# Two head groups share the output bank, its copy, transposes and normalization; the last keys' weighted sum becomes three float32r products

## The chip, the cores and the metric

The kernel runs on one core of one Trainium2 chip. The metric is the device time of an execution in microseconds (us), taken as the median of several runs. Engines are named as in the profile: PE is TensorE (matrix products and transposes), ACT is ScalarE, DVE is VectorE, POOL is GpSimd, SP is the engine that issues most DMAs.

## The reference

The reference is one transformer layer on 4 batches of 512 tokens of width 128: cross attention with 16 heads of 8 on a context of 154 rows, then a mixture of 16 experts with the two best per token, plus a shared expert. Cut to what matters here:

```python
q, k, v = (heads of) layernorm(x) @ Wq.T + bq, ctx @ Wk.T + bk, ctx @ Wv.T + bv
scores = einsum('bhqd,bhkd->bhqk', q, k) / sqrt(8)
scores = where(mask == 0, -inf, scores)
out = einsum('bhqk,bhkd->bhqd', softmax(scores), v)
x = x + out.reshape(4, 512, 128) @ Wo.T + bo
x = x + experts(layernorm(x)) + shared_expert(layernorm(x))
```

## The kernel before

The program is written by hand for each engine: every engine runs its own instruction list in order, and waits on counters that other engines raise (`reach` and `wait_ge`; a wait holds everything behind it on that engine).

**Attention.** The work is cut into 16 units: 4 batches b of 4 groups g of 4 heads each; a unit is written (b,g), and m or 4b + g is its running number. The 154 keys of a head are cut into its first 128 and its last 26. A unit computes five score tiles of 128 x 512 (`scores`, t = 0 to 4): t = 0 holds the last keys of all four heads, 32 rows each, t = 1 to 4 the first 128 keys of one head each. `exponent` on ACT turns each into weights `pf` (five buffers). `weighted` sums them on PE into the one output bank O_: t = 0 is one float32 product of 128 rows and 128 columns with `vl` (L1246), which opens the bank; t = 1 to 4 are four products of 32 columns with `vx`, side by side (L1250). A head has 32 columns there, 8 of values, one of ones that gives the sum of the weights, the rest zero.

After a unit ACT copies the bank to `o_s` (`outputs`, L1027), PE transposes it in four pieces into bank T_ (`turn_out`, L1264), DVE takes the reciprocal of the sums and multiplies (`normalize`, L605 and L607) into `on`. After the four units of a batch `on` is transposed (`turn_batch`), copied by ACT (`turned_outputs`), and projected (`project`). Bank T_ serves all these, and also the transposes of normalized rows (`turn_block` in batch 0, `turn_normed` later).

**Order around the change.** PE works ahead: in unit (b,g) it issues scores 2 to 4 of this unit and, in between, `keys` and `queries` of the unit after the next and the rows of scores from which DVE takes the maxima of the next unit (`score_rows`, L1206 and L1208; `row_max`, L595). It then turns the maxima (`turn_max`), does `weighted` t = 0, `turn_out` of the unit before, scores 0 and 1 of the next unit, and `weighted` t = 1 to 4. The products of `keys` and `queries` are float32r products of operands split into a high and a low part (`split_mm`, L1152 to L1154). Score tile t = 1 and 2 begin with a product that adds the mask (L1234), t = 0 has none.

ACT in a unit: exponents 0 and 1, the key copy `k_hi`, `outputs` of the unit before, exponents 2 and 3, the query copy `q_hi` (L1002), the copy of the maxima into the queries `q_max_rows` (L1008), exponent 4. In batch 0 `norm_rows` (L976, four instructions) normalizes the rows of the next batch: before exponent 2 in (0,1), after exponent 4 in (0,1) and (0,2). In (b,2), b of 1 or more, `copy_rows` follows exponent 4. The score bank alternates between two, so scores n waits for the exponent of n - 2: scores t = 1 of the next unit waits for exponent 4 of this one.

POOL in a unit: `key_stacks` of the unit after the next (L823, L828, L832; they wait for DVE's `key_stack`), `values` of the next unit (L846, L848: they fill `vx` and `vl`), the low part of the next context in g = 1, the reciprocal deviation of the batch before (`batch_inverse_std`, L862 and L864) in g = 1; and `send`, indirect DMAs that scatter rows to the experts' slots: four at the end of (2,3), four at the end of (3,0), eight at the end of (3,3). DVE's `batch_norm` (L406) in (b,1) waits for the reciprocal deviation; behind it in DVE's list stand the next unit's row maxima. Two DMAs that add bias rows are issued by POOL, in (0,3) and (1,1). Before the units POOL splits the shared expert's weights (L856, L858).

**After attention** PE runs the shared expert (`first`, `second`) in one unbroken list into which the last `turn_out`, `turn_batch`, `project` and the routing of the last batch are set, then the 47 tiles of the experts.

Of the kernel before, what the change touches and what calls it, by code (L numbers as in the profile page):

```python
# [25 lines left out]
P = 128  # L26
# [9 lines left out]
QT = S // P  # L36
# [92 lines left out]
def build(nc, x, ctx_t, wq, wk, wv, wo, mask_q, mask_k, bias_cols, bv_rows, bo_rows, bs_rows, wg,  # L129
          w_shared, w_up, w_down, consts, out):  # L130
    stack = ExitStack()
    with stack:
# [58 lines left out]
        vx, vl = sa("vx", [P, NH, 32]), sa("vl", [P, NG, HG, 32])  # L191
# [17 lines left out]
        rinv = sa("rinv", [P, QT, HG])  # L209
# [21 lines left out]
        def key_bank(b, m):  # L231
# [13 lines left out]
         ey_mm, yo_done, out_done, stored, ld_wk, ld_wq, ld_xr, ld_cr, ld_wr, pool_cleared, bias_done, wlo_done, scaled, routing_set, wk_split, biased, w_kept, y_summed, ld_d, ln_eps, half_set, kl_picked, bo_added, q_half, qs_half, mpad_done, q_first) = (sem(n) for n in (  # L245
# [7 lines left out]
            "gate_mm lin_mm esilu_done eh_done ey_mm yo_done out_done stored ld_wk ld_wq ld_xr ld_cr ld_wr pool_cleared bias_done wlo_done scaled routing_set wk_split biased w_kept y_summed ld_d ln_eps half_set kl_picked bo_added q_half qs_half mpad_done q_first").split())  # L253
# [103 lines left out]
        def _(dve):  # L357
# [271 lines left out]
            def batch(b):  # L629
                last = b == B - 1  # L630
                for g in range(NG):
# [37 lines left out]
                    if g or b:  # L669
                        normalize(b, g - 1)  # L670
# [146 lines left out]
        def _(pool):  # L817
# [23 lines left out]
            def values(b, m):  # L841
# [85 lines left out]
            pool.memset(vl[:, :, :, :], 0.0).then_inc(pool_cleared, 1)  # L927
# [5 lines left out]
            pool.memset(vx[:, :, DK:DK + 1], 1.0)  # L933
            pool.tensor_copy(vl[:, :, :, DK:DK + 1], cst[:, C_QUAD:C_QUAD + HG].unsqueeze(1).unsqueeze(3).to_broadcast([P, NG, HG, 1])).then_inc(cleared, 1)
# [20 lines left out]
        def _(act):  # L955
# [54 lines left out]
            def exponent(b, g, t):  # L1010
# [3 lines left out]
                reach(act, pv_mm, b, 20, n + 1 - RP)  # L1014
                act.activation(pf[:, n % RP, :], ps[:, ST_ + n % 2, :], ACT.Exp, scale=DK ** -0.5).then_inc(exp_done, 1)  # L1015
# [8 lines left out]
            def outputs(b, g):  # L1024
                reach(act, pv_mm, b, 20, 5 * g + 5)
                reach(act, ot_mm, b, 4, g)
# [7 lines left out]
            def batch(b):  # L1034
                last = b == B - 1
                for g in range(NG):
# [7 lines left out]
                    if g or b:  # L1044
# [104 lines left out]
        def _(pe):  # L1149
# [6 lines left out]
            def turn_block(c):  # L1156
                pe.wait_ge(xn_done, c + 1)
                if c >= 2:
                    pe.wait_ge(on_done, c - 1)
# [94 lines left out]
            def turn_out(b, m):  # L1254
                reach(pe, os_done, b, 4, m + 1)
                reach(pe, on_done, b, 4, m)
                if m % 4 == 0:
# [366 lines left out]
```

## Time and profile before

| | before |
|---|---|
| median of 3 runs | 286.8 us (286.78 to 287.54) |
| span of the profiled execution | 285.2 us |
| PE busy | 260.6 us (91%) |
| DVE busy | 205.1 us (72%) |
| ACT busy | 149.6 us (52%) |
| POOL busy | 147.4 us (52%) |

The profiled execution has a span of 285.2 us from its first to its last instruction; the time of a run also holds what lies around the span. Times of rows are in us from the start of the span, means in ns. A busy share is an average over all stages; it tells how much an engine does, not what it waits for.

### The profile page before, as it was taken

Reading aid. Unit: us, or ns where it says so; the run is one execution under the profiler, and the core shown is the slowest. Engines: PE = TensorE matmul, PEld = TensorE weight load, DVE = VectorE, ACT = ScalarE, POOL = GpSimd, SP = SyncE. Lnnn points to the kernel's source line nnn. Section 1 sums busy time; section 2 is a strip of 40 time slices with the busy share of each in tenths; the row PEclk is TensorE's granted clock in tenths of the full one; section 3 lists DMA queues with packets and bytes.
Section 4 is the critical chain, followed back from the end, with each engine's and each line's share of the span. In section 5 each row is a group of like instructions: output and inputs, shape, how many; then the busy total and the mean of one; then the engine's idle time right before and its main releaser. Section 6 shows DMA issues by size and latency. Waiting matters only on the chain.

```text
span 285.2 us, 5905 instructions
## 1 busy us (share of the span) xinstructions
PE 260.6 (91%) x1741; PEld 199.8 (70%) x1753; DVE 205.1 (72%) x724; ACT 149.6 (52%) x316; POOL 147.4 (52%) x244
## 2 busy tenths in 40 slices
PE   7889899999899998999998989999999999999930
PEld 7754556556565665665645568898999999999920
DVE  2888566676857878878786598954377877887782
ACT  2545787665666657665665644313155545555500
POOL 3485725665334433458740744673046666666660
PEclk9999999999999999999999999999999999999985
DMA  6999980939893000001100110117846959788366
GB/s 199 385 359 396 404 328 3 110 40 116 239 391 144 1 2 0 0 3 37 39 2 0 47 32 19 58 47 213 236 122 208 296 161 280 259 227 267 72 244 221
DMA packets 28494, 44.25 MB, mean 155 GB/s; under 512 B 2752, under 2 KB 16064, under 8 KB 28464
## 3 DMA queue, kind: packets, MB, share of 16 engines
q1 hardware_dynamic: 21808, 36.57, 38.5%
q0 software_dynamic: 6656, 7.31, 11.9%
q8 instruction: 15, 0.25, 0.3%
q14 instruction: 15, 0.12, 0.1%
HBM read 27.05 MB, written 14.73 MB: 146 GB/s over the span
## 4 chain that ended last, share of the span: by engine, by line
PE 79%; DVE 10%; DMA 4%; issue 3%; ACT 2%; POOL 2%; POOLq 0%; DVEq 0%; SPq 0%; ACTq 0%
PE ps L1490 7%; PE ps L1496 7%; PE ps L1507 7%; PE ps L1208 7%; PE ps L1236 7%; PE ps L1250 6%; PE ps L1419 5%; PE ps L1246 4%; DVE mpad L595 4%; PE ps L1152 4%; PE ps L1206 4%; PE ps L1154 4%; PE ps L1153 4%; PE ps L1220 3%; PE ps L1264 2%
## 5 line engine op out<-in xcount | busy, mean ns | idle before, releaser
L595 DVE TENSOR_REDUCE mpad<-ps 128x2 f32<-128x312 f32 x128 | 55.7, 476 | 23.7 <-PE ps L1208 23.2
L950 POOL DMA_INDIRECT result_rows<-yo,dest x47 | 45.1, 959 | 36.1 <-DVE yo L797 35.5
L823 POOL TENSOR_SCALAR ks<-k_stack,cst 128x160 fp32r<-128x160 f32 x64 | 30.0, 483 | 52.7 <-DVE k_stack L567 52.6
L1015 ACT ACTIVATE pf<-ps 128x512 f32<-128x512 f32 x80 | 46.3, 598 | 14.0 <-PE ps L1250 10.7
L877 POOL DMA_INDIRECT slot_rows<-xr,slot x32 | 31.3, 979 | 22.8 <-issue 22.1
L1208 PE MATMUL ps<-ks,qs 96*128 96x312 f32 x128 | 40.9, 381 | 0.7 <-DVE mpad L595 0.4
L1236 PE MATMUL ps<-qs,ks 128*128 128x512 f32 x64 | 32.9, 517 | 0.5 <-ACT pf L1015 0.5
L1139 ACT ACTIVATE e_s<-ps,wu 128x128 f32<-128x128 f32 x62 | 19.4, 364 | 21.8 <-PE ps L1490 21.8
L1507 PE MATMUL ps<-wd,e_h 128*128 (+1 forms) x188 | 28.6, 276 | 0.6 <-DVE yo L797 0.6
L1208 PEld LDWEIGHTS ps<-ks,qs 96*128 96x128 f32 x128 | 24.1, 193 | 5.5 <-issue 2.9
L1507 PEld LDWEIGHTS ps<-wd,e_h 128*128 128x128 f32 x188 | 24.7, 192 | 0.8 <-issue 0.8
L785 DVE SCALAR_TENSOR_TENSOR e_h<-ps,wu,e_s 128x128 f32<-128x128 f32 x62 | 19.0, 346 | 8.4 <-PE ps L1496 7.7
L1206 PE MATMUL ps<-mq_b,identb 128*128 128x312 bf16 x64 | 19.1, 305 | 4.4 <-DVE mpad L595 3.8
L1206 PEld LDWEIGHTS ps<-mq_b,identb 128*128 128x128 bf16 x64 | 6.1, 96 | 23.1 <-issue 20.1
L1002 ACT ACTIVATE q_part<-ps,mbq,cst 128x512 fp32r<-128x512 f32 x15 | 11.7, 778 | 20.0 <-PE ps L1154 20.0
L1106 ACT ACTIVATE f_s<-ps,vec 128x512 f32<-128x512 f32 x16 | 11.0, 688 | 18.0 <-PE ps L1154 18.0
L1490 PE MATMUL ps<-x_t,wu 128*128 128x128 f32 x124 | 18.9, 275 | 0.0
L1496 PE MATMUL ps<-x_t,wu 128*128 128x128 f32 x124 | 18.9, 275 | 0.0
L1250 PE MATMUL ps<-pf,vx 128*32 128x512 f32 x128 | 17.0, 605 | 0.0
L1246 PE MATMUL ps<-pf,vl 128*128 128x512 f32 x32 | 16.4, 593 | 0.0
L1496 PEld LDWEIGHTS ps<-x_t,wu 128*128 128x128 f32 x124 | 16.3, 192 | 0.0
L1490 PEld LDWEIGHTS ps<-x_t,wu 128*128 128x128 f32 x124 | 16.3, 192 | 0.0
(195 smaller groups left out, 593.3 us busy)
## 6 DMA issues: line engine op xcount, KB each, us to landing
wu<-w_biased SPq DMA_DIRECT2D x31, 322.0 KB, 4.7
wr<-w_up SPq DMA_DIRECT2D x1, 5152.0 KB, 25.3
w_biased<-wr SPq DMA_DIRECT2D x1, 5152.0 KB, 16.7
slot_rows<-zero SPq DMA_DIRECT2D x1, 3120.0 KB, 27.3
xg<-slot_rows SPq DMA_DIRECT2D x12, 260.0 KB
wd<-w_down SPq DMA_DIRECT2D x1, 2048.0 KB, 12.3
xo<-result_rows SPq DMA_DIRECT2D x3, 512.0 KB, 5.0
xs<-bor POOLq DMA_DIRECT2D x1, 1024.0 KB, 11.3
```

What stands on the lines that cost most here:

```text
L595: dve.tensor_reduce(mpad[:, m % 2, step // 2 * 2 + i, 96 + 2 * a:98 + 2 * a], ps[:, KS_ + i, 0:2 * SKM].rearrange("p (c k) -> p c k", c=2) ...
L823: pool.tensor_scalar(ks[:, HG * (m % 4) + j, :], k_stack[:, m % 2, :], cst[:, C_SELM + j:C_SELM + j + 1], cst[:, C_SELO + j:C_SELO + j + 1 ...
L877: pool.indirect_dma_start(out=slot_dram[:, :], out_offset=bass.IndirectOffsetOnAxis(ap=slot[:, k, t:t + 1], axis=0), in_=xr[k][:, t, :], i ...
L950: pool.indirect_dma_start(out=result_dram[:, :], out_offset=bass.IndirectOffsetOnAxis(ap=dest[:, n:n + 1], axis=0), in_=yo[:, n % RO, :], ...
L1015: act.activation(pf[:, n % RP, :], ps[:, ST_ + n % 2, :], ACT.Exp, scale=DK ** -0.5).then_inc(exp_done, 1)
L1206: pe.matmul(o, identb[:, :], mq_b[:, q:q + 1, :].to_broadcast([P, 2, SKM]), start=True, stop=False, skip_group_check=True)
L1208: pe.matmul(o, qs[0:96, m % 4, P * q:P * q + P], ks[0:96, h:h + 2, 0:SKM], start=False, stop=True, skip_group_check=True).then_inc(smax_mm, 1)
L1236: pe.matmul(o, lhs, qs[:, g, :], start=t == 0, stop=True, skip_group_check=True).then_inc(st_mm, 1)
L1250: last = pe.matmul(ps[32 * j:32 * j + 32, O_, :], vx[:, HG * g + j, :], pf[:, n % RP, :], start=False, stop=True, skip_group_check=True)
L1490: last = pe.matmul(ps[:, A_ + n % 2, P * c:P * c + P], weights[:, P * c:P * c + P], rows, start=True, stop=True)
L1496: last = pe.matmul(ps[:, B_ + n % 2, P * c:P * c + P], weights[:, H + P * c:H + P * c + P], rows, start=True, stop=True)
L1507: last = pe.matmul(o, e_h[:, n % RH, P * c:P * c + P], wd[:, bass.ds(e, 1), D * c:D * c + D].rearrange("p a n -> p (a n)"), start=c == 0, ...
```

## The change

Two units, an even group and the odd one behind it, share the output bank. Each head keeps 32 columns, of which the even group uses 0 to 8 and the odd group 16 to 24. The first product of the even group opens the bank; the odd group adds to it. So `outputs`, `turn_out` and `normalize` run once for two units: in (b,2) for groups 0 and 1, in (b+1,0) for groups 2 and 3, and at the end for the last two. `normalize` then works on 32 sums and 256 columns. The rows of `wo` are permuted on the host to the new order of columns.

The product of the last keys becomes three float32r products: high values with high weights, high values with low weights, low values with high weights. The high weights `p_hi` come from a second exponent of score tile 0 on ACT, written as float32r just ahead of the first. The low weights are a subtraction of 128 x 512 on POOL (`low_weights`, at the head of each unit's list there, after exponent 0), and `weighted` t = 0 waits for it. `values` on POOL writes the scaled values to `v_q`, copies them to `vl_hi` and subtracts to get `vl_lo`. Some waits for bank T_ follow the new order. The diff, without the declarations of counters:

```diff
-        vx, vl = sa("vx", [P, NH, 32]), sa("vl", [P, NG, HG, 32])
+        vx, v_q = sa("vx", [P, NH, 32]), sa("v_q", [P, HG, DK])
+        vl_hi, vl_lo = sa("vl_hi", [P, NG, HG, 32], F32R), sa("vl_lo", [P, NG, HG, 32], F32R)
+        p_hi, p_lo = sa("p_hi", [P, S], F32R), sa("p_lo", [P, S], F32R)
...
             def normalize(b, m):
-                reach(dve, ot_mm, b, 4, m + 1)
-                if m % 4 == 0:
+                reach(dve, ot_mm, b, 2, m // 2 + 1)
+                if m % 4 == 1:
                     reach(dve, ont_mm, b, 1, m // 4)
-                o = ps[:, T_, :].rearrange("p (q j c) -> p q j c", q=QT, j=HG)
+                o = ps[:, T_, :].rearrange("p (q k c) -> p q k c", q=QT, c=16)
                 dve.reciprocal(rinv[:, :, :], o[:, :, :, DK]).then_inc(rinv_done, 1)
-                reach(dve, rinv_done, b, 4, m + 1)
-                dve.tensor_tensor(on[:, :, 32 * (m % 4):32 * (m % 4) + 32].rearrange("p q (j d) -> p q j d", d=DK),
-                                  o[:, :, :, 0:DK], rinv[:, :, :].unsqueeze(3).to_broadcast([P, QT, HG, DK]),
+                reach(dve, rinv_done, b, 2, m // 2 + 1)
+                cols = slice(64 * (m % 4 // 2), 64 * (m % 4 // 2) + 64)
+                dve.tensor_tensor(on[:, :, cols].rearrange("p q (k d) -> p q k d", d=DK), o[:, :, :, 0:DK],
+                                  rinv[:, :, :].unsqueeze(3).to_broadcast([P, QT, 2 * HG, DK]),
                                   ALU.mult).then_inc(on_done, 1)
...
-                    if g or b:
+                    if g == 2 or g == 0 and b:
                         normalize(b, g - 1)
...
+                at = slice(16 * (m % 2), 16 * (m % 2) + DK)
-                pool.tensor_copy(vx[:, HG * (m % 4):HG * (m % 4) + HG, 0:DK],
+                pool.tensor_copy(vx[:, HG * (m % 4):HG * (m % 4) + HG, at],
                                  v_all[:, 0, cols].rearrange("p (h d) -> p h d", d=DK)).then_inc(vx_done, 1)
-                pool.tensor_tensor(vl[:, m % 4, :, 0:DK],
-                                   v_all[:, 1, cols].rearrange("p (j d) -> p j d", d=DK),
+                reach(pool, vl_done, b, 4, m)
+                pool.tensor_tensor(v_q[:, :, :], v_all[:, 1, cols].rearrange("p (j d) -> p j d", d=DK),
                                    cst[:, C_QUAD:C_QUAD + HG].unsqueeze(2).to_broadcast([P, HG, DK]),
-                                   ALU.mult).then_inc(vl_done, 1)
+                                   ALU.mult).then_inc(vq_done, 1)
+                reach(pool, vq_done, b, 4, m + 1)
+                pool.tensor_copy(vl_hi[:, m % 4, :, at], v_q[:, :, :]).then_inc(vh_done, 1)
+                reach(pool, vh_done, b, 4, m + 1)
+                pool.tensor_tensor(vl_lo[:, m % 4, :, at], v_q[:, :, :], vl_hi[:, m % 4, :, at].bitcast(F32),
+                                   ALU.subtract).then_inc(vl_done, 1)
+
+            def low_weights(b, m):
+
+                reach(pool, exp_done, b, 20, 5 * m + 1)
+                pool.tensor_tensor(p_lo[:, :], pf[:, 0, :], p_hi[:, :].bitcast(F32), ALU.subtract).then_inc(p_low_done, 1)
...
                 for g in range(NG):
+                    low_weights(b, g)
...
+                if t == 0:
+                    act.activation(p_hi[:, :], ps[:, ST_ + n % 2, :], ACT.Exp, scale=DK ** -0.5)
                 act.activation(pf[:, n % RP, :], ps[:, ST_ + n % 2, :], ACT.Exp, scale=DK ** -0.5).then_inc(exp_done, 1)
...
-                    if g or b:
+                    if g == 2 or g == 0 and b:
                         outputs(b, g - 1)
...
             def weighted(b, m, t):
-                reach(pe, exp_done, b, 20, 5 * m + (1, 5, 5, 5, 5)[t])
                 if t == 0:
-                    reach(pe, os_done, b, 4, m)
+                    reach(pe, p_low_done, b, 4, m + 1)
+                else:
+                    reach(pe, exp_done, b, 20, 5 * m + 5)
+                if t == 0:
+                    if m % 2 == 0:
+                        reach(pe, os_done, b, 2, m // 2)
                     reach(pe, vx_done, b, 4, m + 1)
                     reach(pe, vl_done, b, 4, m + 1)
-                    last = pe.matmul(ps[:, O_, :], vl[:, g, :, :], pf[:, n % RP, :], start=True, stop=False,
-                                     skip_group_check=True)
+                    for i, (v, p) in enumerate(((vl_hi, p_hi), (vl_hi, p_lo), (vl_lo, p_hi))):
+                        last = pe.matmul(ps[:, O_, :], v[:, g, :, :], p[:, :], start=i == 0 and m % 2 == 0, stop=False,
+                                         skip_group_check=True)
...
-                    if g or b:
+                    if g == 2 or g == 0 and b:
                         turn_out(b, g - 1)
...
-        "wo": np.asarray(L0_xattn_Wo).T,
+        "wo": np.asarray(L0_xattn_Wo).T.reshape(2, 2, HG, DK, D).transpose(0, 2, 1, 3, 4).reshape(D, D),
```

## Rows read from the trace of the kernel before

**Rows 1.** Busy time by stretch, batch 1: PE, PEld, DVE, ACT, POOL, clock, DMA.

```profile
55.09:91.46 36.37, 34.89 (x201) 21.77 (x204) 24.28 (x70) 22.78 (x41) 16.05 (x36) 1.00 0.78 190
```

**Rows 2.** Costliest groups by shape: count, busy us and mean ns, idle before.

```profile
L1015 ACT ACTIVATE pf<-ps 128x512 f32<-128x512 f32 x80 | 46.3, 598 | 14.0 <-PE ps L1250 10.7 <-PE ps L1236 2.4
L858 POOL TENSOR_TENSOR w<-w_raw,w 128x512 fp32r<-128x512 f32 x2 | 2.6, 1280 | 0.2
L848 POOL TENSOR_TENSOR vl<-v_all,cst 128x32 f32<-128x32 f32 x16 | 3.8, 239 | 0.0
```

**Rows 3.** Timeline (start, length), unit (1,2) to (1,3); last two rows (3,2) to (3,3).

```profile
79.09 0.39 PE L1153 MATMUL ps<-x_lo,wq_hi 128*128 128x512 f32 x1
79.32 0.40 PE L1154 MATMUL ps<-x_hi,wq_lo 128*128 128x512 f32 x1
79.76 0.78 ACT L1002 ACTIVATE q_part<-ps,mbq,cst 128x512 fp32r<-128x512 f32 x1 [0.72 <-PE ps L1154]
80.24 1.02 PE L1246 MATMUL ps<-pf,vl 128*128 128x512 f32 x2
80.56 0.59 ACT L1008 ACTIVATE qs<-ps 32x512 fp32r<-32x512 f32 x1
81.10 0.60 PE L1264 MATMUL ps<-cst,o_s 128*128 128x128 f32 x4
81.18 0.60 ACT L1015 ACTIVATE pf<-ps 128x512 f32<-128x512 f32 x1
81.46 0.47 PE L1236 MATMUL ps<-qs,ksl 128*128 128x512 f32 x1
81.83 0.39 PE L1234 MATMUL ps<-mk_b,identb 128*128 128x512 bf16 x1
...
153.82 0.60 ACT L1015 ACTIVATE pf<-ps 128x512 f32<-128x512 f32 x1
154.54 0.39 PE L1234 MATMUL ps<-mk_b,identb 128*128 128x512 bf16 x1
```

**Rows 4.** Timeline of batch 0: exponents and the products they release, and norm_rows.

```profile
20.36 1.09 ACT L1015 ACTIVATE pf<-ps 128x512 f32<-128x512 f32 x2 [0.58 <-PE ps L1236]
21.22 0.39 PE L1234 MATMUL ps<-mk_b,identb 128*128 128x512 bf16 x1
...
31.18 0.17 DVE L377 SCALAR_TENSOR_TENSOR nmr<-mv,rstd 128x12 f32<-128x12 f32 x1 [0.66 <-POOL rstd L864]
31.56 1.64 ACT L976 ACTIVATE on_t<-xs,nmr,rstd 128x128 f32<-128x128 f32 x4
...
47.30 1.06 ACT L1015 ACTIVATE pf<-ps 128x512 f32<-128x512 f32 x2
48.10 0.58 PE L1236 MATMUL ps<-qs,ks 128*128 128x512 f32 x1
```

**Rows 5.** POOL's waits from 126.95 to 146.9, then timeline rows of unit (3,1).

```profile
POOL var L862 <- DVE mv L397: 1.5, 1, 1.5
POOL ks L823 <- DVE k_stack L567: 0.6, 2, 0.4
...
145.77 1.05 POOL L864 TENSOR_TENSOR rstd<-var,half 128x4 f32<-128x4 f32 x1
148.35 0.34 DVE L406 TENSOR_SCALAR on_t<-xs,mv,rstd 128x128 f32<-128x128 f32 x1
149.99 0.29 PE L1206 MATMUL ps<-mq_b,identb 128*128 128x312 bf16 x1 [0.87 <-DVE mpad L595]
```

**Rows 6.** Line L823 on POOL (ns min/median/max), and one timeline row of DVE.

```profile
L823 POOL TENSOR_SCALAR ks<-k_stack,cst x64: 467/478/758, 12.0 to 142.3; 128x160 fp32r<-128x160 f32 x64
...
11.98 0.47 DVE L549 TENSOR_SCALAR mq_b<-mq_raw 128x616 bf16<-128x616 int32 x1
```

**Rows 7.** Timeline of PE in the last unit (3,3).

```profile
160.10 0.64 PE L1264 MATMUL ps<-cst,o_s 128*128 128x128 f32 x4
160.66 1.07 PE L1250 MATMUL ps<-pf,vx 128*32 128x512 f32 x8
```

More of the change, by code:

```diff
@@ L208, in build @@
         o_s = sa("o_s", [P, S])
-        rinv = sa("rinv", [P, QT, HG])
+        rinv = sa("rinv", [P, QT, 2 * HG])
         on = sa("on", [P, QT, D])
@@ L244, in build @@
          x2_done, tx_mm, xgt_done, meta_done, gate_mm, lin_mm, esilu_done, eh_done,
-         ey_mm, yo_done, out_done, stored, ld_wk, ld_wq, ld_xr, ld_cr, ld_wr, pool_cleared, bias_done, wlo_done, scaled, routing_set, wk_split, biased, w_kept, y_summed, ld_d, ln_eps, half_set, kl_picked, bo_added, q_half, qs_half, mpad_done, q_first) = (sem(n) for n in (
+         ey_mm, yo_done, out_done, stored, ld_wk, ld_wq, ld_xr, ld_cr, ld_wr, pool_cleared, bias_done, wlo_done, scaled, routing_set, wk_split, biased, w_kept, y_summed, ld_d, ln_eps, half_set, kl_picked, bo_added, q_half, qs_half, mpad_done, q_first, vq_done, vh_done, p_low_done) = (sem(n) for n in (
             "ld_x ld_c ld_w ld_m ld_ctx ld_b zeroed dve_step cleared scanned "
@@ L252, in build @@
             "silu_done h_done w2_mm x2_done tx_mm xgt_done meta_done "
-            "gate_mm lin_mm esilu_done eh_done ey_mm yo_done out_done stored ld_wk ld_wq ld_xr ld_cr ld_wr pool_cleared bias_done wlo_done scaled routing_set wk_split biased w_kept y_summed ld_d ln_eps half_set kl_picked bo_added q_half qs_half mpad_done q_first").split())
+            "gate_mm lin_mm esilu_done eh_done ey_mm yo_done out_done stored ld_wk ld_wq ld_xr ld_cr ld_wr pool_cleared bias_done wlo_done scaled routing_set wk_split biased w_kept y_summed ld_d ln_eps half_set kl_picked bo_added q_half qs_half mpad_done q_first vq_done vh_done p_low_done").split())
         ld_f = [sem(f"ld_f{par}") for par in range(2)]
@@ L926, in _ @@
             pool.memset(vx[:, :, :], 0.0)
-            pool.memset(vl[:, :, :, :], 0.0).then_inc(pool_cleared, 1)
+            pool.memset(vl_hi[:, :, :, :].bitcast(F32), 0.0)
+            pool.memset(vl_lo[:, :, :, :].bitcast(F32), 0.0).then_inc(pool_cleared, 1)
             pool.wait_ge(ln_var, 1)
@@ L932, in _ @@
             pool.wait_ge(ld_c, 32)
-            pool.memset(vx[:, :, DK:DK + 1], 1.0)
-            pool.tensor_copy(vl[:, :, :, DK:DK + 1], cst[:, C_QUAD:C_QUAD + HG].unsqueeze(1).unsqueeze(3).to_broadcast([P, NG, HG, 1])).then_inc(cleared, 1)
+            pairs = vx[:, :, :].rearrange("p (a u j) c -> p a u j c", u=2, j=HG)
+            for u in range(2):
+                pool.memset(pairs[:, :, u, :, 16 * u + DK:16 * u + DK + 1], 1.0)
+            quads = cst[:, C_QUAD:C_QUAD + HG].unsqueeze(2)
+            for g in range(NG):
+                col = 16 * (g % 2) + DK
+                last = pool.tensor_copy(vl_hi[:, g, :, col:col + 1], quads)
+            last.then_inc(cleared, 1)
             key_stacks(0, 0)
@@ L1025, in outputs @@
                 reach(act, pv_mm, b, 20, 5 * g + 5)
-                reach(act, ot_mm, b, 4, g)
+                reach(act, ot_mm, b, 2, g // 2)
                 act.activation(o_s[:, :], ps[:, O_, :], ACT.Copy).then_inc(os_done, 1)
@@ L1157, in turn_block @@
                 pe.wait_ge(xn_done, c + 1)
-                if c >= 2:
-                    pe.wait_ge(on_done, c - 1)
+                if c == 2:
+                    pe.wait_ge(xlo_done, c)
+                if c == 3:
+                    pe.wait_ge(on_done, 1)
                 for q in range(QT):
@@ L1254, in turn_out @@
             def turn_out(b, m):
-                reach(pe, os_done, b, 4, m + 1)
-                reach(pe, on_done, b, 4, m)
-                if m % 4 == 0:
-                    reach(pe, x1_done, b, 1, m // 4)
+                reach(pe, os_done, b, 2, m // 2 + 1)
+                reach(pe, on_done, b, 2, m // 2)
                 if m % 4 == 1:
                     reach(pe, turned_lo, b, 1, m // 4)
-                if b == 0 and 0 <= m < QT - 1:
-                    pe.wait_ge(xlo_done, m + 2)
+                    if b == 0:
+                        pe.wait_ge(xlo_done, QT - 1)
+                elif b == 1:
+                    pe.wait_ge(xlo_done, QT)
                 for q in range(QT):
@@ L1269, in turn_normed @@
                 reach(pe, normed, b, 1, nb + 1)
-                if nb:
-                    reach(pe, on_done, b, 4, 1)
                 for q in range(QT):
@@ L1306, in turn_batch @@
             def turn_batch(b, nb):
-                reach(pe, on_done, b, 4, 4 * nb + 4)
+                reach(pe, on_done, b, 2, 2 * nb + 2)
                 for q in range(QT):
```

## The prediction

> **What bounds the kernel now.** I read the busy times by stretch first: in the attention of one batch TensorE is busy 34.89 of 36.37 us at full granted clock [rows 1], so its work looks like the price of everything. That figure doesn't say which wait ends last, so I read the timeline of TensorE and ScalarE across one unit boundary, unit (1,2) to unit (1,3) [rows 3]; I write (b,g) for batch and head group. The last product of `queries` starts at 79.32. ScalarE then runs three instructions back to back: the query copy L1002 (79.76), the row of maxima L1008 (80.56), the last exponent of the old unit (81.18, 0.60 long, so to 81.78). TensorE meanwhile does the float32 product of the last keys L1246 (80.24), `turn_out` L1264 (81.10), the first score product of the next unit (81.46), and at 81.83 the mask product L1234 of the second one. By the code that last one waits for the last exponent (`scores`, t = 1, count 5m+5), and it stands 0.05 us behind its end. So at a boundary two chains of nearly equal length end together, and ScalarE's ends last. Nothing that TensorE does between `queries` and L1234 can bring L1234 forward. The pattern repeats at all 15 boundaries; the largest distance is at the last one, 153.82 + 0.60 = 154.42 against 154.54, which is 0.12 [rows 3]. Four others show 0.09, ten show 0.05 to 0.07. With 0.05 as the hand-over, all of them together have about 0.2 us to give.
>
> **TensorE's part of the change.** The product L1246 comes as two passes and holds TensorE from 80.24 to 81.10, 0.86 us; float32r products of 512 columns follow each other at 79.32 - 79.09 = 0.23 us [rows 3], so three take 0.70: 0.16 less, in 16 units. `turn_out` occupies 81.46 - 81.10 = 0.36 us and disappears in 8 units. Summed over the boundaries that is 15 x 0.16 + 7 x 0.36 = 4.9 us, all between `queries` and L1234, where ScalarE ends last. I take 0.2 us of it, the slack above. The eighth `turn_out` that goes is in the last unit (3,3), where no next scores follow: it starts at 160.10 and the weighted sums start at 160.66 [rows 7], and nothing else holds those. That is 0.56 us by the starts and 0.36 by the rows of a boundary; I take 0.5. The 0.16 of that unit is hidden, since the `rank_rows` between waits for VectorE's choice.
>
> **ScalarE's part.** Eight output copies go and 16 exponents of 0.60 us [rows 2] come, each ahead of the one that releases `scores` t = 2 and the low weights. Where the exponents follow each other they start 0.49 apart (two take 1.09) [rows 4]. In an ordinary unit ScalarE idles behind the first exponent until the weighted sums are done, so the extra one is covered. In batch 0 it isn't:
> - Unit (0,0): the first exponent starts at 20.36. With another ahead of it, it ends at 20.36 + 0.49 + 0.60 = 21.45; with a hand-over of 0.05 the mask product now at 21.22 [rows 4] starts at 21.50: +0.28.
> - Units (0,2) and (0,3): `norm_rows`, four instructions in ScalarE's queue, end straight into the exponents. In (0,3) these start at 47.30, two in 1.06, so 0.47 apart [rows 4]. The released product would start at 47.30 + 0.47 + 0.60 + 0.05 = 48.42 against 48.06 (0.04 ahead of the row at 48.10): +0.36. Of this pattern there are two; the other gives 0.34.
> - In (0,1) an output copy no longer stands ahead of `norm_rows`, which starts at 31.56 while the scale that it needs is ready at 31.18 + 0.17 = 31.35 [rows 4]. That returns 0.21 less 0.06 of hand-over, 0.15.
>
> TensorE runs on behind these without idle, so they reach the end: 0.28 - 0.15 + 0.34 + 0.36 = 0.83 us. Bounds: nothing, and 0.98 without the return.
>
> **GpSimd's part.** Each unit adds the low weights, a subtraction of the very form of L858, 1.28 us, and to `values` a copy and a subtraction: like L848 0.24 us each [rows 2], with two waits on itself some 0.05 apiece, 0.59. Over a unit of 9 us that fits. Queued behind the low weights are `key_stacks` (waits for VectorE anyway), in (0,3) and (1,1) two bias DMAs issued by GpSimd (their readers come many units later), and the sends. The sends are where it doesn't fit. From the end of `values` at 126.95 to the end of the reciprocal deviation L864 at 145.77 + 1.05 = 146.82 GpSimd runs eight sends, two key stacks and two `values`; it waited there 1.5 us for the statistics and 0.6 us for key stacks [rows 5], the other gaps are between sends. Added are two low weights and three longer `values` (the one just ahead counts too): 2 x 1.28 + 3 x 0.59 = 4.33. Less 2.1 of waiting, the reciprocal deviation is done 2.2 us later, at 149.05. VectorE's `batch_norm` of unit (3,1), now at 148.35 [rows 5], waits for it; behind it in VectorE's queue is the next row maximum, and TensorE already idles 0.87 us for that at 149.99 [rows 5]. So the wait reaches the end: 149.05 + 0.10 - 148.35 = 0.8 us. Bounds: 0 if the gaps between sends take some of it, 1.4 if the 0.6 gives nothing. The stall of the low weights before the product itself (ready about 144.1 in (3,1)) falls into TensorE's slack at the boundary.
>
> **VectorE's part.** Eight normalizations become one of double width each for two; at the odd groups they stood in time in which VectorE then waited for TensorE, at the even ones a longer one starts 0.16 earlier. I take zero; if the cover failed in the two units where slot arithmetic follows, it would cost about 0.15 each. The zeroing at the start lies in GpSimd's idle time. The permuted `wo` is done on the host.
>
> **The shared port.** GpSimd's multiplication L823 usually takes 478 ns but once 758, and a long mask conversion of VectorE's from SBUF to SBUF (L549, 11.98) stands beside the first of them [rows 6]: something holds it up. The Trainium skill, "SBUF — State Buffer", section "Who interferes with whom", says that VectorE and GpSimd share a pair of SBUF ports which one instruction locks for its whole length, so that the second to start blocks. It speaks against this change, which puts 16 long two-input subtractions on GpSimd; by it the sum below would be that of the rival on the port.
>
> **Sum.** 0.83 + 0.8 - 0.5 - 0.2 = +0.9 us. The profiled execution has a span of 285.2 us, so 286.1; the median of the runs is 286.8, 1.6 us around the span, which I leave as it is. Forecast: **287.7 us**. A difference of 0.3% is 0.86 us, about what a measurement of this kernel can tell from no change, so the forecast stands just past that bound.
>
> **Rivals.**
> 1. GpSimd keeps up (not slower). One mechanism, in unit (3,1): if the added work there is under 2.1 us of waiting plus 1.4 of lead of the reciprocal deviation over `batch_norm` (148.35 - 146.82 - 0.10), so 3.5 us, the 0.8 falls away: 286.9. For it: the gaps of 0.3 between sends might shrink; against: 4.33 is well above 3.5 and L858 shows the same time twice.
> 2. The port is locked. The low weights of (3,2) are next in GpSimd's queue the moment that the reciprocal deviation is done, just as `batch_norm` is released. If the subtraction goes first and blocks it, add 1.28: 289.0. For it: the 758 ns; against: no other row of L823 is so long, and `batch_norm` never ran beside GpSimd work in this trace.
> 3. TensorE's saving reaches the end. If L1234 stood behind TensorE alone, the 4.9 would replace the 0.2: 283.0. For it: TensorE shows as busy nearly throughout [rows 1]; against: 0.05 us between exponent and L1234, at ten boundaries of 15.
> 4. The change doesn't do what it says: float32r products here take as long as a pass of the old one, 0.43. Then `weighted` takes 1.29, and at the seven boundaries that keep `turn_out` L1234 comes about 0.43 later: 287.7 + 0.2 + 3.0 = 290.9. Against: 0.23 in [rows 3].
>
> **How the numbers follow.** Forecast 0.46 (about 0.29 of it beyond 0.3%, 0.17 within), rival 1 0.23, rival 2 0.15, rival 3 0.12, rival 4 0.04. Slower 0.29 + 0.15 + 0.04 = 0.48; within 0.3% 0.17 + 0.23 = 0.40; faster 0.12. The range leaves out rivals 3 and 4. Low end: neither loss of the last batch and little of batch 0's, 286.8 - 0.56 - 0.2 = 286.0. High end: 0.98 + 1.4 - 0.36 + 1.28 = 3.3 above 286.8 is 290.1 with every bound at its worst; I stop at 289.8.
>
> **What would show it.** Right: L1234 still 0.05 us behind the last exponent at the boundaries, with TensorE idle ahead of it by several tenths, most at odd groups; in (0,0), (0,2), (0,3) the third scores waiting for the exponent; `batch_norm` of unit (3,1) waiting for GpSimd; weighted sums directly behind `rank_rows` in (3,3). Wrong: boundaries shorter by half a microsecond (rival 3), no wait ahead of that `batch_norm` (rival 1), VectorE instructions stretched beside the low weights (rival 2), products 0.43 apart (rival 4). It would also be wrong if a low-weights wait at the head of TensorE's queue outlasted the boundary's slack in other units.

## The result, and the profile after

The changed kernel takes **295.17 us** (median of 4 runs, 294.06 to 296.10) against 286.80 before: 1.0288 times as long, 95% interval 1.0254 to 1.0322. The forecast was 287.7 us, the range ended at 289.8. The profiled execution spans 294.3 us, 9.1 more than before. From its page, the span, the busy times and the clock in 40 slices of 7.4 us:

```profile
span 294.3 us, 5903 instructions
PE 262.3 (89%) x1737; PEld 202.6 (69%) x1737; DVE 207.8 (71%) x708; ACT 153.9 (52%) x324; POOL 175.4 (60%) x297
PEclk9799989999999999999997799999999999999985
```

To see where the 9.1 us went I take one mark per unit, the start on TensorE of its first score product (tile ksl), and subtract the kernel before's mark. What the difference grows by from one mark to the next was lost in that unit (us; "rest" runs from the start of unit (3,3)'s scores to the end of the span and is good to 0.1, as spans are read to 0.1; the columns right of "after" are experiments told below):

```
unit           after  again  share_only  no_low  one_low  std_first  held  busy_half
to first mark   0.82  -0.03    -0.16     -0.07    -0.11      0.01   -0.17    -0.08
(0,0)           0.27   0.27    -0.02      0.27     0.27      0.27    0.28     0.26
(0,1)           1.84   1.79    -0.48     -0.46     1.74      0.59   -0.48     1.79
(0,2)+(0,3)     0.85   0.83     0.14      0.86     0.85      0.85    0.83     0.85
(1,0)..(2,0)   -0.17  -0.15    -0.01     -0.12    -0.13     -0.17   -0.12    -0.14
(2,1)           0.97   0.96    -0.04     -0.03    -0.06      0.99   -0.08     0.96
(2,2)..(3,0)    0.11   0.15     0.28      0.13     0.14      0.12    0.13     0.14
(3,1)           0.54   0.51    -0.04      0.05    -0.09      0.52    0.52     0.57
(3,2)           3.41   4.05     0.26      0.11     0.11      2.63    0.09     1.80
rest            0.46   1.02     0.87      0.16    -0.22      1.09    0.50     0.25
span, in all    9.1    9.4      0.8       0.9      2.5       6.9     1.5      6.4
```

Three units hold 6.2 of the 9.1 us: (0,1), (2,1) and (3,2). The timeline of the changed kernel in these three (start and length in us; GpSimd's subtraction is L865, `p_lo`):

```profile
29.93 2.30 POOL L878 TENSOR_TENSOR rstd<-var,half 128x12 f32<-128x12 f32 x1
32.20 1.26 POOL L865 TENSOR_TENSOR p_lo<-pf,p_hi 128x512 fp32r<-128x512 f32 x1
32.26 1.22 DVE L379 SCALAR_TENSOR_TENSOR nmr<-mv,rstd 128x12 f32<-128x12 f32 x1 [0.65 <-POOL rstd L878]
34.03 0.29 PE L1232 MATMUL ps<-mq_b,identb 128*128 128x312 bf16 x1 [1.70 <-DVE mpad L597]
...
104.86 1.28 POOL L865 TENSOR_TENSOR p_lo<-pf,p_hi 128x512 fp32r<-128x512 f32 x1 [1.43 <-ACT pf L1039]
104.95 1.22 DVE L488 TENSOR_TENSOR q_jump<-q_new,q_last 128x16 f32<-128x16 f32 x1
107.61 0.71 PE L1234 MATMUL ps<-ks,qs 96*128 96x312 f32 x2 [0.82 <-DVE mpad L597]
...
153.48 1.05 POOL L878 TENSOR_TENSOR rstd<-var,half 128x4 f32<-128x4 f32 x1
154.52 1.26 POOL L865 TENSOR_TENSOR p_lo<-pf,p_hi 128x512 fp32r<-128x512 f32 x1
154.56 2.06 DVE L408 TENSOR_SCALAR on_t<-xs,mv,rstd 128x128 f32<-128x128 f32 x4 [0.91 <-POOL rstd L878]
157.16 0.29 PE L1232 MATMUL ps<-mq_b,identb 128*128 128x312 bf16 x1 [2.82 <-DVE mpad L597]
...
161.31 0.63 PE L1277 MATMUL ps<-p_lo,vl_hi 128*128 128x512 f32 x1
```

Each time a VectorE operation (in the third case the first of the four in `batch_norm`) starts 0.04 to 0.09 us behind a subtraction on GpSimd and ends at most 0.1 us behind the subtraction's end. The negated mean took 0.17 us before [rows 4] and takes 1.22; `q_jump` takes 1.22 where the same arithmetic beside it takes 0.17; the four of `batch_norm` take 2.06 with 0.34 for one before [rows 5]. In two of the three the VectorE operation had been waiting for GpSimd's reciprocal deviation, and the subtraction is the next thing in GpSimd's queue, so the two start together by the program's order, not by chance. Behind each stands TensorE, idle for row maxima. Outside these units two more operations are stretched beside a subtraction: `slot` at 165.15, in "rest" (1.00 us instead of 0.17), and `full_up` at 138.93 (0.64, but 0.70 in `no_low` below, which has no subtraction). The other eleven subtractions stretch no VectorE operation.

Behind the longest stalls TensorE's granted clock falls. Windows of the changed kernel (busy us of PE, PEld, DVE, ACT, POOL with counts, then the granted clock, DMA share and GB/s):

```profile
28.00:32.00 4.00, 3.76 (x23) 2.03 (x23) 2.33 (x11) 2.48 (x6) 2.93 (x5) 1.00 1.04 396
32.00:36.00 4.00, 1.85 (x11) 1.20 (x9) 3.11 (x6) 2.75 (x7) 2.79 (x5) 0.92 1.04 411
36.00:40.00 4.00, 3.83 (x16) 2.85 (x14) 2.16 (x4) 2.53 (x5) 2.85 (x9) 0.65 1.02 407
...
152.00:156.00 4.00, 2.35 (x13) 1.10 (x9) 2.31 (x4) 2.28 (x4) 3.77 (x10) 1.00 0.00 0
156.00:160.00 4.00, 2.13 (x12) 1.63 (x12) 3.23 (x10) 0.60 (x1) 0.68 (x3) 0.78 0.02 4
160.00:164.00 4.00, 4.00 (x14) 3.10 (x14) 1.22 (x4) 2.54 (x5) 0.00 (x0) 0.50 0.00 0
164.00:168.00 4.00, 3.55 (x22) 1.55 (x20) 3.33 (x19) 2.05 (x5) 2.36 (x2) 0.86 0.00 0
```

0.50 is the lower of the two levels, 1.2 of 2.4 GHz; all these stretches had stood at 1.00 before. The 0.82 us ahead of the first mark is no part of the loss: in the second execution it is gone (column "again").

### The profile page after: what moved, and what is told of

It reads as the page before. It is cut to its first block, busy times and chain, and to the rows that moved or that the text cites. A ratio compares the mean times of both kernels' runs of the same rounds, so it can differ in the third digit from the quotient of the medians.

```text
span 294.3 us, 5903 instructions
## 1 busy us (share of the span) xinstructions
PE 262.3 (89%) x1737; PEld 202.6 (69%) x1737; DVE 207.8 (71%) x708; ACT 153.9 (52%) x324; POOL 175.4 (60%) x297
## 4 chain that ended last, share of the span: by engine, by line
PE 60%; DVE 13%; POOL 9%; ACT 8%; issue 5%; DMA 3%; POOLq 0%; ACTq 0%; DVEq 0%; SPq 0%
PE ps L1519 7%; PE ps L1525 7%; PE ps L1536 7%; PE ps L1234 5%; PE ps L1448 5%; PE ps L1176 4%; PE ps L1178 4%; PE ps L1177 3%; PE ps L1262 3%; PE ps L1281 3%; DVE mpad L597 3%; POOL slot_rows L891 3%; PE ps L1232 3%; ACT q_part L1024 2%; ACT pf L1039 2%
## 5 line engine op out<-in xcount | busy, mean ns | idle before, releaser
L826 POOL TENSOR_SCALAR ks<-k_stack,cst 128x160 fp32r<-128x160 f32 x64 | 30.7, 533 | 23.3 <-DVE k_stack L569 23.2
L1234 PE MATMUL ps<-ks,qs 96*128 96x312 f32 x128 | 42.0, 389 | 1.7 <-DVE mpad L597 1.4
L865 POOL TENSOR_TENSOR p_lo<-pf,p_hi 128x512 fp32r<-128x512 f32 x16 | 20.4, 1274 | 24.8 <-ACT pf L1039 24.7
L1262 PE MATMUL ps<-qs,ks 128*128 128x512 f32 x64 | 33.7, 530 | 0.5 <-ACT pf L1039 0.5
L1234 PEld LDWEIGHTS ps<-ks,qs 96*128 96x128 f32 x128 | 24.9, 200 | 6.9 <-issue 4.3
```

What stands on the lines that cost most here:

```text
L826: pool.tensor_scalar(ks[:, HG * (m % 4) + j, :], k_stack[:, m % 2, :], cst[:, C_SELM + j:C_SELM + j + 1], cst[:, C_SELO + j:C_SELO + j + 1 ...
L1234: pe.matmul(o, qs[0:96, m % 4, P * q:P * q + P], ks[0:96, h:h + 2, 0:SKM], start=False, stop=True, skip_group_check=True).then_inc(smax_mm, 1)
L1262: pe.matmul(o, lhs, qs[:, g, :], start=t == 0, stop=True, skip_group_check=True).then_inc(st_mm, 1)
```

## The experiments

My theory after the comparison: **the subtraction on GpSimd** costs, by (i) stopping VectorE where both start together, (ii) its place in GpSimd's queue, ahead of a reciprocal deviation and behind four scatters, and (iii) the slower clock that follows the stalls. Rivals: the sharing of the bank; the second exponent and the three products; TensorE's own wait for the low weights.

**The change again, and its two halves.** `share_only` keeps `vl` and the one float32 product, without `p_hi` and `p_lo`; `split_only` keeps a bank, copy, turn and normalization for every unit, with the three products.

> The changed kernel once more, so that it stands on the same chip as the three below: 294 to 296 us. Of the 8.4 us over the kernel before, about 0.8 us lies before 20 us in the changed kernel's profiled execution (the warm-up matmuls end later, at a lower granted clock). If that belongs to the change, it shows here again; if it is a matter of the single execution, this profile's first scores for the last keys start within 0.2 us of the kernel before's, and the total still is 294 or more.

> One part alone: the shared output bank with its copy, transposes and normalization; the last keys keep their one float32 product, and neither a second exponent nor a subtraction on GpSimd is there. Theory (the subtraction on GpSimd, 1.28 us sixteen times, is what costs: it holds VectorE up, is late for TensorE in the last batch, and each stall lets TensorE's clock fall): 286.3 us, that is 0.5 us below before for the turn that falls away in the last unit, the other removed turns hidden behind ScalarE's chain. Rival A (the larger normalization and the copy moved to every second unit delay the row maxima): 290 us or more. Rival B (the removed copies and transposes do reach the end): 283 us.

> The other part alone: every unit keeps its own output bank, copy, turn and normalization; the last keys' sum is three float32r products, with the second exponent on ScalarE, the subtraction on GpSimd and the split of the values. Theory (the subtraction costs): 294 to 296 us, as with both parts, with VectorE operations stretched to about 1.2 us behind the start of a subtraction, and p_lo late in the last batch. Rival A (the sharing costs): 287 to 288 us.

Measured: again 295.97 us; sharing alone 287.90 (ratio 1.0025, interval 1.0008 to 1.0042); splitting alone 296.33 (1.0303, 1.0268 to 1.0337). The whole loss is in the split; rival A of the sharing falls, and so does rival B, the 283. But sharing alone doesn't give the 0.5 us either. Up to the last expert it does: by the table its mark at (3,3) is 0.07 us ahead of before's, the first product of the shared expert starts at 161.11 instead of 161.66, and the experts' last four products at 272.49 instead of 273.11, 0.62 ahead. The gain is lost after the last product, while results are scattered, read back and added: from the end of the last scatter to the first of the last four additions 282.01 - 276.05 = 5.96 us, before 281.18 - 276.68 = 4.50. That stretch waits for DMA alone and differed by up to 1.5 us between the profiled executions of kernels that don't touch it; why, I haven't tried to find out.

**Without the subtraction.**

```diff
-                    low_weights(b, g)
-                    reach(pe, p_low_done, b, 4, m + 1)
+                    reach(pe, exp_done, b, 20, 5 * m + 1)
-  ((vl_hi, p_hi), (vl_hi, p_lo), (vl_lo, p_hi))
+  ((vl_hi, p_hi), (vl_hi, p_hi), (vl_lo, p_hi))
```

> The changed kernel without the subtraction on GpSimd alone: the middle one of the three products takes the high weights instead of the low ones, so it computes something else there; products, second exponent, split values and sharing stay. Theory (the subtraction costs, by the shared port, by GpSimd's queue and by the clock behind the stalls): 287.0 us (before, plus 0.8 for the second exponent in batch 0, less 0.5 for the last turn), at most 288 with the start of the changed kernel's profile, and the granted clock back to 1.00 between 30 and 40 us and at the end of the last batch. Rival C (the second exponent and the three products themselves cost): 291 to 295 us.

Measured 287.98 us (1.0039, 1.0022 to 1.0056): 8.0 less than the change beside it on the same chip. This kernel leaves the low weights out of the sum, so its result differs. The second exponent, three products, the split of the values and the sharing together cost 1.1 us. Against `share_only` the table shows what the second exponent, the three products and the split values do in batch 0: 0.29 + 0.02 + 0.72 = 1.03 us in the units (0,0) to (0,3). In the rest of the attention there is nothing of that size, but "rest" is 0.7 us shorter than in `share_only`, and the two medians differ by 0.1 us only.

**One subtraction put back**, in unit (0,1), read by nobody; ScalarE alone waits for it, in (0,2), before it writes `p_hi` again.

```diff
+                    if b == 0 and g == 1:
+                        low_weights(b, g)
...
+                if t == 0 and b == 0 and g == 2:
+                    act.wait_ge(p_low_done, 1)
```

> The kernel without subtractions (middle product from the high weights again, so another result), plus one single subtraction on GpSimd, in unit (0,1), whose output nobody reads. Theory (the port: while GpSimd's 1.28 us instruction runs, a VectorE operation that reads and writes SBUF waits for its end, TensorE starves, its clock falls): that one instruction gives back what unit (0,1) lost between the two kernels, 2.25 us, so 290.2 us, with the negated mean of unit (0,1) at about 1.2 us instead of 0.17 and a granted clock under 1.00 between 32 and 40 us. Rival (it is TensorE's wait for the low weights, or their queue on GpSimd, that costs): 288.0 us, as without any.

Measured 289.82 us (1.0097, 1.0067 to 1.0128). In the profile unit (0,1) loses 1.74 us where `no_low` gains 0.46, so one instruction whose result nobody reads costs 2.20 in this unit; by the medians, 289.82 - 287.98, it costs 1.8. The rival falls. Timeline of GpSimd, VectorE and TensorE, and below it two windows with the granted clock:

```profile
31.28 1.26 POOL L865 TENSOR_TENSOR p_lo<-pf,p_hi 128x512 fp32r<-128x512 f32 x1
31.35 1.22 DVE L379 SCALAR_TENSOR_TENSOR nmr<-mv,rstd 128x12 f32<-128x12 f32 x1 [0.66 <-POOL rstd L878]
33.11 0.29 PE L1235 MATMUL ps<-mq_b,identb 128*128 128x312 bf16 x1 [1.72 <-DVE mpad L597]
```

```profile
32.00:36.00 4.00, 2.44 (x12) 1.97 (x13) 2.57 (x7) 3.36 (x8) 2.75 (x6) 0.84 1.04 411
36.00:40.00 4.00, 3.88 (x14) 2.42 (x12) 2.10 (x4) 2.67 (x6) 1.97 (x6) 0.73 1.03 410
```

VectorE's delay is 1.22 - 0.17 = 1.05 us; the other 1.15 I put down to the clock, and `std_first` below bears it out.

**The subtraction in four pieces** of 128 columns.

```diff
-                pool.tensor_tensor(p_lo[:, :], pf[:, 0, :], p_hi[:, :].bitcast(F32), ALU.subtract).then_inc(p_low_done, 1)
+                for i in range(4):
+                    c = slice(P * i, P * i + P)
+                    last = pool.tensor_tensor(p_lo[:, c], pf[:, 0, c], p_hi[:, c].bitcast(F32), ALU.subtract)
+                last.then_inc(p_low_done, 1)
```

> The changed kernel with each subtraction cut into four of 128 columns, issued one behind the other (four times some 0.35 us by the width, so up to 0.2 us more in all). Theory with a port that is given up between instructions: the longest hold falls from 1.22 to about 0.35 us, the stall in (0,1) and in (2,1) and their clock loss go, the queue on GpSimd in the last batch stays: 291 to 293 us. The same theory with a port that GpSimd takes again at once: VectorE's operations still stretch to over 1 us and the time stays at 296. Rival (the wait for the low weights costs): 296 to 299 us, since they come later.

Measured 292.72 us (292.45 to 295.88; 1.0241, 1.0183 to 1.0298), inside the first branch; the rival falls, since the low weights come 0.4 us later and the kernel is faster. In (0,1) and in (2,1) the stretching falls to the length of one piece (0.43 us), but in (2,1) several operations are stretched in turn, and the unit still loses 0.69 us instead of 0.97; and it doesn't fall everywhere. Timeline of both engines:

```profile
32.24 0.41 DVE L379 SCALAR_TENSOR_TENSOR nmr<-mv,rstd 128x12 f32<-128x12 f32 x1 [0.67 <-POOL rstd L881]
103.02 1.71 POOL L867 TENSOR_TENSOR p_lo<-pf,p_hi 128x128 fp32r<-128x128 f32 x4 [1.44 <-ACT pf L1042]
103.11 0.40 DVE L488 TENSOR_TENSOR q_jump<-q_new,q_last 128x16 f32<-128x16 f32 x1
103.54 0.43 DVE L489 TENSOR_TENSOR piece<-piece,q_jump 128x64 f32<-128x64 f32 x1
...
135.86 1.70 POOL L867 TENSOR_TENSOR p_lo<-pf,p_hi 128x128 fp32r<-128x128 f32 x4
136.81 2.35 DVE L476 TENSOR_SCALAR full_up<-cum 128x16 int32<-128x16 f32 x1
137.55 1.87 POOL L826 TENSOR_SCALAR ks<-k_stack,cst 128x160 fp32r<-128x160 f32 x4
```

At 103 the two engines take turns, one VectorE operation to a piece. At 136.81 `full_up`, 16 columns, stays for 2.35 us (0.16 in the shortest of its four), through the last two pieces and most of four key-stack instructions. VectorE works without a pause from there to the next row maxima; TensorE then idles 1.51 us at 143.68, its clock is 0.58 in 144 to 148, and unit (3,1) loses 2.86 us. So a cut helps where VectorE gets in between, and one case shows that it need not.

**The order on GpSimd**, in the last batch.

```diff
                     if not last or g + 2 < NG:
                         key_stacks(b, g + 2)
+                    if last and g == 1:
+                        batch_inverse_std(b, -1)
                     if not last or g + 1 < NG:
                         values(b, g + 1)
-                    if g == 1 and b:
+                    if g == 1 and b and not last:
                         batch_inverse_std(b, -1)
```

> The changed kernel with one change of order on GpSimd: in unit (3,1) the reciprocal standard deviation goes ahead of the next unit's values (0.98 us of GpSimd's time). Theory: it then ends at about 152.7 us where VectorE comes free for the normalization at 152.76, so the 0.92 us wait goes, and the subtraction of (3,2) starts about 1 us behind the normalization's start, so its 0.95 us of stretching goes too; TensorE's stall of 2.82 us in (3,2) falls to about 0.9 and with it the slow clock behind it (some 2.2 us more): 292 us (296 less 4.1). Rival (the slow clock there is not the stall's doing): 294 us, the stall gone and the matmuls behind it still at 0.63 us. Rival (the queue does not matter): 296 us.

Measured 294.25 us (1.0262, 1.0242 to 1.0282): 1.7 us below the 296.0 of the change, where I had expected 4. The wait for the reciprocal deviation goes, the stretching doesn't: VectorE comes free earlier than I reckoned, the subtraction starts inside `batch_norm`, and TensorE still idles 2.07 us and loses clock.

```profile
151.58 2.26 DVE L408 TENSOR_SCALAR on_t<-xs,mv,rstd 128x128 f32<-128x128 f32 x4
152.50 1.26 POOL L865 TENSOR_TENSOR p_lo<-pf,p_hi 128x512 fp32r<-128x512 f32 x1
154.38 0.29 PE L1234 MATMUL ps<-mq_b,identb 128*128 128x312 bf16 x1 [2.07 <-DVE mpad L597]
```

This execution shows something else in (0,1): the negated mean is stretched to the same 1.22 us, TensorE idles the same 1.72 us, yet the granted clock stays at 1.00 and the unit loses 0.59 instead of 1.79. The stall's own price is thus 0.59 + 0.46 = 1.05 us, and the slower clock doesn't follow it in every execution. Of the gain over `again` in the profile, 1.2 us come from there and not from the order, 1.4 from (3,2).

**Work for TensorE in the stall** of (3,2).

```diff
+                    if last and g == 2:
+                        reach(pe, x1_done, b, 1, 0)
+                        for i in range(20):      # busy_half: range(10)
+                            pe.matmul(ps[:, T_, 0:P], zero[:, 0:P], zero[:, P:2 * P], start=True, stop=True)
                     if next1:
                         score_rows(b, g + 1, 2)
```

> The changed kernel with 20 small matmuls of zeros into an idle bank (some 0.13 us each, 2.6 us in all) where TensorE stalls for 2.82 us in unit (3,2), so that it has work while it waits. Theory (the stall itself cost 1.9 us, and another 2.2 us came from the lower clock that followed it): the clock stays at 1.00 up to 162 us, the matmuls behind take 0.40 instead of 0.63 us: 293.8 us. Rival (the clock falls for another reason): 296 us, the same 0.63 us.

> The changed kernel with 10 instead of 20 matmuls of zeros in the stall of unit (3,2): the 20 took 4.62 us, so 10 take 2.3 us, less than the stall of 2.82. Theory: the stall stays, its clock loss goes, the start of the next unit's scores comes 1.7 us after that of the kernel without subtractions in the step from (3,1) to (3,2), where the changed kernel had 3.94: 293.8 us if nothing else is lost. Rival (clock not the stall's doing): 3.9 us there, 296 us.

With 20 products 295.64 us: each takes two passes, they last 4.62 us instead of 2.6 and outlast the stall by 1.5. The clock does stay at 1.00 up to 164 us, but is 0.57 in 168 to 172. So that run settles little. With 10 products 293.56 us (1.0232, 1.0217 to 1.0247); timeline of TensorE, and below it two windows:

```profile
153.35 2.39 PE L1369 MATMUL ps<-zero 128*128 128x128 f32 x20
156.29 0.29 PE L1232 MATMUL ps<-mq_b,identb 128*128 128x312 bf16 x1 [0.56 <-DVE mpad L597]
159.56 0.40 PE L1277 MATMUL ps<-p_lo,vl_hi 128*128 128x512 f32 x1
```

```profile
156.00:160.00 4.00, 2.98 (x18) 2.38 (x19) 2.88 (x7) 1.07 (x2) 0.00 (x0) 1.00 0.00 0
160.00:164.00 4.00, 4.00 (x26) 2.19 (x25) 3.14 (x12) 3.31 (x8) 1.18 (x1) 1.00 0.00 0
```

The stall is as long as ever (TensorE does nothing useful from 153.35 to 156.29), but what follows runs at full clock: the product that took 0.63 us takes 0.40, and unit (3,2) loses 1.80 us instead of 4.05. So 2.25 us of that unit were the clock's (1.6 against the 3.41 of the first execution).

**The subtraction held back** in three units, with the order of `std_first`.

```diff
                 reach(pool, exp_done, b, 20, 5 * m + 1)
+                if (b, m) == (0, 1):
+                    pool.wait_ge(scaled, 1)
+                if (b, m) == (2, 1):
+                    pool.wait_ge(max_done, 32 * b + 8 * (m + 1) + 1)
+                if (b, m) == (3, 2):
+                    pool.wait_ge(normed, b)
                 pool.tensor_tensor(p_lo[:, :], pf[:, 0, :], p_hi[:, :].bitcast(F32), ALU.subtract).then_inc(p_low_done, 1)
```

> The changed kernel with all its work, the subtraction on GpSimd only started later in the three units where VectorE met it on the path: in (0,1) behind the negated mean, in (2,1) behind the first row maxima that follow the slot arithmetic, in (3,2) behind the normalization; and with the reciprocal standard deviation of the last batch ahead of the values. Theory (the price is where VectorE meets the subtraction, with the slow clock behind it, and not the subtraction's length or TensorE's wait for it): 288.5 us, that is 288.0 without any subtraction plus 0.5 for unit (3,1), where the subtraction stands behind four scatters; no clock row under 1.00 in the attention stage. Rival (the low weights come late wherever they are held): 292 us or more.

Measured **288.63 us** (1.0077, 1.0060 to 1.0094). All 16 subtractions are there, 1.28 us each, and 7.3 us of the loss are gone by starting three of them later, with the reciprocal deviation of the last batch moved forward. Timeline of the end of (3,1) and of (3,2):

```profile
145.31 0.50 PE L1285 MATMUL ps<-p_hi,vl_hi 128*128 128x512 f32 x1 [0.20 <-POOL p_lo L871]
149.31 1.29 DVE L408 TENSOR_SCALAR on_t<-xs,mv,rstd 128x128 f32<-128x128 f32 x4
150.53 0.86 DVE L597 TENSOR_REDUCE mpad<-ps 128x2 f32<-128x312 f32 x2
150.75 1.27 POOL L871 TENSOR_TENSOR p_lo<-pf,p_hi 128x512 fp32r<-128x512 f32 x1 [0.48 <-ACT pf L1047]
```

The row maxima, which VectorE reads from PSUM, run beside the subtraction and take what they always take. What remains in (3,1) is 0.52 us, 0.47 more than in `no_low`. About half of it is TensorE's wait for the low weights, whose subtraction stands behind four scatters. The other half comes ahead of that: a row maximum is 0.25 us late, behind slot arithmetic (`full_up` to `nb`) that VectorE finished later, where GpSimd's subtraction and the key stacks behind it ran.

**The subtraction on VectorE** instead, behind the queries' stack (`low_vector`) or first in the unit (`vector_early`).

```diff
+            def low_part(b, m):
+                reach(dve, exp_done, b, 20, 5 * m + 1)
+                dve.tensor_tensor(p_lo[:, :], pf[:, 0, :], p_hi[:, :].bitcast(F32), ALU.subtract).then_inc(p_low_done, 1)
```

> The changed kernel with the subtraction on VectorE, behind the queries' stack in each unit, so that GpSimd holds no port for it and no queue grows there; VectorE gets some 0.7 us more in each of 16 units (the 128x512 additions at the end of the program take 0.69). Theory: the losses with GpSimd go (288.0), and what VectorE is late for takes their place: between 288.0, if it idles there, and 288.0 plus 16 times 0.7 = 299, if each is on the path; TensorE's waits for row maxima were 3.8 us in all before, so most units have slack: 290 us. Rival (the three products themselves cost when their operand comes from another engine): 296 us.

> The subtraction on VectorE again, now first in each unit, ahead of the first row maxima of the next unit, where VectorE stands idle for 0.86 to 2.5 us in the kernel without subtractions (in (2,1) from 110.3 to 111.84 us, with the exponents ready at 110.83). Theory: a subtraction of 0.70 us fits there in nearly every unit, GpSimd neither holds VectorE up nor is late, and the time is that of the kernel without subtractions, 288.0 us, to 289.0. Rival (the place does not matter, VectorE has no room for it): 300 us or more, as with the subtraction behind the queries' stack.

The first took 315.89 us in its fastest run and 322.77 to 324.29 in the other three, far outside what I expected: VectorE takes only 0.68 us for it, but there it stands behind statistics and normalizations, and TensorE waits for `p_lo` at the head of its queue (2.49 us at 82.13, for one; 26.6 in all in the profiled run, one of the three), and VectorE then for TensorE. The second took 291.73 (1.0182, 1.0156 to 1.0208): better, but 3.7 us above `no_low`. Against `no_low` it loses 0.6 us in each of the units (1,2), (2,2) and (3,2), where `batch_norm` fills the gap that I had counted on, and 0.9 in (0,0). There the subtraction on VectorE is itself held up beside a subtraction of GpSimd's, of the shared expert's weights:

```profile
21.67 1.28 POOL L873 TENSOR_TENSOR w<-w_raw,w 128x512 fp32r<-128x512 f32 x1
21.79 1.71 DVE L604 TENSOR_TENSOR p_lo<-pf,p_hi 128x512 fp32r<-128x512 f32 x1
```

VectorE's idle time is not free either.

## Why the prediction was wrong, step by step

- **TensorE's saving is hidden**: right. L1260 (L1234 before) still starts 0.05 us behind the exponent at the boundaries (113.94 behind 113.29 + 0.60), and from (1,0) to (3,2) the marks moved by +0.45 us with sharing alone and by +0.14 in `no_low`, not by minus three. The 0.2 us of slack that the sum took did not come either. The three products follow at 0.23 us [rows 3]; rivals 3 and 4 did not occur.
- **The turn in (3,3)**: right up to the experts, not in the total; `share_only` gains 0.55 us at the first product of the shared expert, 0.07 of it earlier, but "rest", where the sum had minus 0.5, came out 0.87 us longer than before's there and 0.16 in `no_low`.
- **The second exponent in batch 0**: +0.28, +0.34, +0.36 were measured as 0.27, 0.50, 0.36 (`no_low`). The return in (0,1) was mis-sized: 0.46 instead of 0.15. Sum 0.67 against 0.83.
- **GpSimd's queue in the last batch**: right as far as it went, `batch_norm` waits 0.91 us where 0.8 was forecast. It took nothing for the low weights of (3,1) themselves: they come late behind the scatters, and with VectorE's late slot arithmetic the unit loses 0.5 us.
- **The shared port**: the step that failed, with the clock behind it. I left it out of the sum and gave it, as a rival with a chance of 0.15, one place and 1.28 us. The mechanism and the place were right; the stretching there measured 2.06 - 1.11 = 0.95 (the four take 1.11 in `no_low`). But it struck in (0,1) and (2,1) too. [rows 4] held the sign: the negated mean was released by GpSimd's reciprocal deviation, exactly as `batch_norm` is, and the subtraction was to be next in GpSimd's queue there as well. I read that row for another term. The argument against, that L823 is nearly always 478 ns, told nothing: it shows what VectorE does to GpSimd in units where both seldom start together. The Trainium skill, "SBUF — State Buffer", section "Who interferes with whom", says that the engine which issues first takes the shared ports for its whole instruction and that VectorE operations with two SBUF inputs, or copies and scalar operations in a fast mode, are blocked while a `tensor_reduce` is not. The runs agree: 0.17 against 1.22 us for two inputs from SBUF, 0.34 against 1.29 for the first operation of `batch_norm` in (3,2), 0.86 for two row maxima, read from PSUM, beside a subtraction and 0.87 without one. Beside pieces that GpSimd issues back to back a blocked operation stayed longer than one of them, 2.35 us in `quarters`. That it is a port which the two engines contend for, and not something else that they share, no run shows by itself; the runs show which operations are held up, by what, and until when.
- **The clock**: a term that I put at nothing. I took full clock from [rows 1] and let each stall cost its own length. In (3,2) a stall made longer by 2.82 - 0.87 = 1.95 us cost 4.05, of which 2.25 went with ten dummy products; in (0,1) 1.05 us of stall cost 2.2 in six of seven profiled executions, and 1.05 in the seventh.

The price of the subtraction is, by the change run again less `no_low`: 2.25 in (0,1), 0.99 in (2,1), 0.46 in (3,1) and 3.94 in (3,2), 7.6 us together, of which the forecast had 0.8. The other 1 us that is missing lies in what is left without the subtraction: 0.83 - 0.5 - 0.2 = 0.1 us by the forecast, 1.1 by `no_low`.

## What to carry to other kernels

Before GpSimd gets a long instruction, list every VectorE operation on the path that reads SBUF and can start while it runs, above all those released by the GpSimd instruction just ahead of it: that pair meets every time. Where they meet, starting the long one a microsecond later by a wait on VectorE's result can cost nothing; done in three places, with one reordering on GpSimd, it was worth 7.3 of 8.0 us here. A new stall of TensorE cost about twice its length in most executions here, by the slower clock behind it (1.05 us cost 2.2, 1.95 cost 4.05), so it is priced with what follows it.

## What the runs showed of the hardware that I had not expected

- One 1.26 us instruction on GpSimd whose result nobody reads cost 2.20 us in its unit and 1.8 us of the kernel's time (`one_low`).
- A blocked VectorE operation is not always let in when the GpSimd instruction ends: 0.40 us beside pieces of 0.43, but 2.35 us through two such pieces and most of four further instructions (`quarters`).
- The same stall of 1.7 us in (0,1) was followed by a lower clock in six of the seven profiled executions that have it (0.73 to 0.92 from 32 to 36 us, and 0.65 to 0.85 from 36 to 40 us) and by none in the seventh (`std_first`: 1.00 and 1.00), a difference of 1.2 us where the kernels are the same up to there.
